# Last output chunk of each attention stage parted by batches; the gated output bias goes into the residual on GpSimd

**Profile.** The page is one execution under the profiler, slowest core; times in us unless marked ns, Lnnn a source line. Parts: engine busy times, 40 slices in busy tenths (PEclk is TensorE's granted clock), DMA queues, the critical chain, the costliest instruction groups (busy, mean ns, idle before and its releaser), DMA issues. The chain is left out here.

```text
span 1244.9 us, 28580 instructions
## 1 busy us (share of the span) xinstructions
PE 975.1 (78%) x9932; PEld 495.1 (40%) x9932; DVE 847.0 (68%) x1711; ACT 657.4 (53%) x1301; POOL 474.3 (38%) x623
## 2 busy tenths in 40 slices
PE   3788676898389999999778886290788678876997
PEld 2444454455234434444332335170444432333342
DVE  5788637886668667676678966163788669943453
ACT  2277312585255555555427961170288327964886
POOL 4126101563245555555512731405004103312886
PEclk9899868799689999999987995595889978996999
DMA  7662004210044444444254100311531051102332
GB/s 217 218 214 83 1 1 136 62 48 2 1 121 131 129 134 121 133 125 131 74 178 147 37 2 5 91 53 45 183 94 37 2 172 37 36 2 43 102 95 69
DMA packets 111900, 109.31 MB, mean 88 GB/s; under 512 B 16251, under 2 KB 87107, under 8 KB 110883
## 3 DMA queue, kind: packets, MB, share of 16 engines
q1 hardware_dynamic: 109476, 104.57, 28.1%
q0 software_dynamic: 1024, 2.10, 0.6%
q10 hardware_dynamic: 1280, 1.05, 0.4%
HBM read 83.83 MB, written 23.53 MB: 86 GB/s over the span
## 5 line engine op out<-in xcount | busy, mean ns | idle before, releaser
L839 ACT ACTIVATE work<-ps 128x384 f32<-128x384 f32 (+1 forms) x640 | 301.4, 533 | 126.1 <-PE ps L680 79.8
L943 DVE TENSOR_REDUCE bmax<-ps 128x6 f32<-128x768 f32 (+1 forms) x320 | 332.9, 1055 | 35.7 <-PE ps L658 22.9
L1758 POOL TENSOR_TENSOR work<-Ks,work 128x512 f16<-128x512 f32 x196 | 226.8, 1157 | 165.0 <-ACT work L1846 159.8
L1771 PE MATMUL ps<-ao,wf 128*128 128x512 f16 x984 | 247.9, 384 | 7.8 <-DVEq L1870 4.3
L1894 DVE TENSOR_TENSOR Ks<-ps,Qs 128x512 f32<-128x512 f32 x192 | 132.7, 691 | 53.6 <-ACT ps L1838 42.4
L705 PE MATMUL ps<-work,V 128*18 128x256 f32 (+1 forms) x2560 | 161.1, 364 | 0.9 <-ACT work L839 0.9
L1787 PE MATMUL ps<-work,wf 128*128 128x512 f16 x588 | 159.3, 380 | 2.5 <-POOL work L1758 2.5
L669 PE MATMUL ps<-Qs,Ks 32*128 32x256 f16 x640 | 136.1, 289 | 15.6 <-DVE bmax L943 10.2
L1771 PEld LDWEIGHTS ps<-ao,wf 128*128 (+1 forms) x984 | 88.8, 99 | 140.3 <-issue 44.3
L1838 ACT ACTIVATE work<-ps 128x512 f32<-128x512 f32 x132 | 78.8, 597 | 114.8 <-PE ps L1771 112.8
L984 POOL TENSOR_SCALAR mx<-bmax 128x16 f16<-128x16 f32 x80 | 20.3, 254 | 298.2 <-DVE bmax L949 174.0
(11 more groups left out here) (260 smaller groups left out, 1481.3 us busy)
## 6 DMA issues: line engine op xcount, KB each, us to landing
Qs<-scrC SPq DMA_DIRECT2D x256, 128.0 KB, 3.0
Qs<-scrQ SPq DMA_DIRECT2D x40, 256.0 KB, 3.1
Ks<-scrK SPq DMA_DIRECT2D x40, 256.0 KB, 3.3
Qs<-scrC SPq DMA_DIRECT2D x32, 256.0 KB, 3.2
scrK<-work SPq DMA_DIRECT2D x60, 128.0 KB, 2.1
scrQ<-work SPq DMA_DIRECT2D x60, 128.0 KB, 2.6
Qs<-mxT SPq DMA_DIRECT2D x320, 1.0 KB
wf<-in_L_w SPq DMA_DIRECT2D x4, 896.0 KB, 4.7
```

Of the source, the lines that this page charges most:

```text
L839: act.activation(prob[:, g % PROBS, 0:W1], ps[:, ring_bank("score", g), 0:W1], ACT.Exp, scale=float(att["dk"]) ** -0.5).then_inc(exped, 1)
L943: dve.tensor_reduce(bmax[:, n // 4 % 2, 2 * (n % 4):2 * (n % 4) + 2, 0:NB], ps[:, b0:b0 + 2, 0:W1].rearrange("p i (n w) -> p i n w", n=NB) ...
L1758: pool.tensor_tensor(hparts[:, (m + r) % 4, 1, :], weighted(m + r), hparts[:, (m + r) % 4, 0, :], ALU.subtract).then_inc(second, 1)
L1771: ins = pe.matmul(out, weight_parts(which, wpart, j), xh[:, xpart, c * CH:(c + 1) * CH], start=(i == 0), stop=(i == 2))
```

**Timings so far.**

| | us |
|---|---|
| median of 3 runs | 1249.05 |
| lowest, highest | 1245.17, 1252.75 |
| profiled execution, its own time | 1246.67 |
| its span | 1244.9 |

**Task.**

```python
# layer l = 0..3, a = l; g = tanh(g_xattn)
out = merge_heads(softmax(q k^T / sqrt(dk) + mask) v)      # (8, 256, 128)
y = out @ Wo + bo                                          # layer 0: rows masked by q before bo is added
x = x + g[l] * y
# then the expert block normalises x: (x - mean) / sqrt(var + 1e-5)
# fifth attention: y = out @ o_w + o_b, no gate and no residual here
```

**Patch.** The output goes in five chunks instead of four: tiles 0-4, 4-8, 8-12, 12-14 (batch 6, at step 75) and 14-16 (batch 7, at step 80). Except in the fifth attention, GpSimd multiplies the output bias by the gate once and adds it to x in the fill, a chunk after VectorE has normalised that chunk. `add_output` is then one VectorE operation a chunk, x = y * gate + x (in the first attention one a tile, with gate times row mask as its factor). The statistics of chunks 2 and 3 are taken one chunk later than they were: after the next chunk's copy.

```diff
--- before.py
+++ after.py
@@ -131,6 +131,7 @@
         keep = sb("keep", [P, T], BF16)
         qkeep = sb("qkeep", [P, NT])
         gate = sb("gate", [P, 8])
+        qgate = sb("qgate", [P, NT])
         Vz = sb("V", [P, NT, VW + 2 * VW * H])
         V = Vz[:, :, VW:].rearrange("p t (h w) -> p t h w", w=2 * VW)
         stats = sb("stats", [P, NT, 6])
@@ -459,16 +460,20 @@
     return early if early < NPAIR else max(LEAD + 8 * b + 12, NPAIR)
 
 
+OUT_TILES = [(0, 4), (4, 8), (8, 12), (12, 14), (14, 16)]
+NOUT = len(OUT_TILES)
+
+
 def out_step(c):
 
-    return NPAIR + 4 * c if c < 3 else turn_step(NB8 - 1) + 1
+    return NPAIR + 4 * c if c < 3 else NPAIR + 11 if c == 3 else turn_step(NB8 - 1) + 1
 
 
 def ring_places():
 
 
     rows_at, turn_at, out_at, place = {}, {}, {}, 0
-    for s in range(out_step(3) + 1):
+    for s in range(out_step(NOUT - 1) + 1):
         if s < NPAIR:
             rows_at[s] = place
             place += 1
@@ -476,7 +481,7 @@
             if s == turn_step(b) and s >= NPAIR:
                 turn_at[b] = place
                 place += 1
-        for c in range(4):
+        for c in range(NOUT):
             if s == out_step(c):
                 out_at[c] = place
                 place += 1
@@ -484,7 +489,7 @@
 
 
 ROWS_AT, TURN_AT, OUT_AT = ring_places()
-STEPS = out_step(3) + 2
+STEPS = out_step(NOUT - 1) + 2
 EARLY = min(TURN_AT)
 
 
@@ -536,8 +541,8 @@
     projected, high, low, low_masked, kept = (
         sem(f"p{a}_{k}") for k in ("projected", "high", "low", "low_masked", "kept"))
     written = [sem(f"p{a}_written{k}") for k in range(4)]
-    v_projected, v_copied, bias_made, bias_written = (
-        sem(f"p{a}_{k}") for k in ("v_projected", "v_copied", "bias_made", "bias_written"))
+    v_projected, v_copied, bias_made, bias_written, bias_added = (
+        sem(f"p{a}_{k}") for k in ("v_projected", "v_copied", "bias_made", "bias_written", "bias_added"))
 
     loaded = [sem(f"a{a}_loaded{k}") for k in range(4)]
     rows_done, rows_read = sem(f"a{a}_rows_done"), sem(f"a{a}_rows_read")
@@ -723,24 +728,24 @@
 
             def turn_output(c):
 
-                item = OUT_AT[c]
-                late = [TURN_AT[b] + 1 for b in range(2 * c, 2 * c + 2) if b >= EARLY]
-                pe.wait_ge(divided, min(2 * c + 2, EARLY))
+                item, (t0, t1) = OUT_AT[c], OUT_TILES[c]
+                late = [TURN_AT[b] + 1 for b in range(t0 // 2, t1 // 2) if b >= EARLY]
+                pe.wait_ge(divided, min(t1 // 2, EARLY))
                 pe.wait_ge(rows_read, max([item - 1] + late))
-                for k in range(4):
-                    t = 4 * c + k
-                    ins = pe.transpose(ps[:, 2 * (item % 2), k * P:(k + 1) * P], ao[:, t * D:(t + 1) * D], ident[:])
+                for t in range(t0, t1):
+                    ins = pe.transpose(ps[:, 2 * (item % 2), (t - t0) * P:(t - t0 + 1) * P], ao[:, t * D:(t + 1) * D],
+                                       ident[:])
                 ins.then_inc(o_turned, 1)
 
             def project_output(c):
 
-                bank = 2 * (OUT_AT[c] % 2) + 1
+                bank, (t0, t1) = 2 * (OUT_AT[c] % 2) + 1, OUT_TILES[c]
                 pe.wait_ge(o_copied, c + 1)
                 if own:
-                    ins = pe.matmul(ps[:, bank, :], w("o"), ao[:, c * CH:(c + 1) * CH], start=True, stop=True)
+                    ins = pe.matmul(ps[:, bank, 0:(t1 - t0) * P], w("o"), ao[:, t0 * P:t1 * P], start=True, stop=True)
                 else:
-                    for k in range(4):
-                        ins = pe.matmul(ps[:, bank, k * P:(k + 1) * P], ao[:, c * CH + k * P:c * CH + (k + 1) * P], w("o"),
+                    for t in range(t0, t1):
+                        ins = pe.matmul(ps[:, bank, (t - t0) * P:(t - t0 + 1) * P], ao[:, t * P:(t + 1) * P], w("o"),
                                         start=True, stop=True)
                 ins.then_inc(o_projected, 1)
 
@@ -783,7 +788,7 @@
                 for b in range(NB8):
                     if n == turn_step(b):
                         turn_sums(b)
-                for c in range(NC):
+                for c in range(NOUT):
                     if n == out_step(c):
                         turn_output(c)
                     if n == out_step(c) + 1:
@@ -908,33 +913,42 @@
 
             def copy_turned(c):
 
+                t0, t1 = OUT_TILES[c]
                 dve.wait_ge(o_turned, c + 1)
-                dve.tensor_copy(ao[:, c * CH:(c + 1) * CH], ps[:, 2 * (OUT_AT[c] % 2), :]).then_inc(o_copied, 1)
+                dve.tensor_copy(ao[:, t0 * P:t1 * P], ps[:, 2 * (OUT_AT[c] % 2), 0:(t1 - t0) * P]).then_inc(o_copied, 1)
 
             def add_output(c):
 
+                t0, t1 = OUT_TILES[c]
                 dve.wait_ge(o_projected, c + 1)
-                y = ps[:, 2 * (OUT_AT[c] % 2) + 1, :]
+                y = ps[:, 2 * (OUT_AT[c] % 2) + 1, 0:(t1 - t0) * P]
                 if own:
-                    dve.tensor_scalar(xnT[:, c * CH:(c + 1) * CH], y, cols[:, C_OFF["o", 4]:C_OFF["o", 4] + 1], None,
+                    dve.tensor_scalar(xnT[:, t0 * P:t1 * P], y, cols[:, C_OFF["o", 4]:C_OFF["o", 4] + 1], None,
                                       ALU.add).then_inc(rows_read, 1)
                     return
-                bo = rows[:, R_OFF["o", a]:R_OFF["o", a] + D]
-                fresh = ao[:, c * CH:(c + 1) * CH]
+                if c == 0:
+                    dve.wait_ge(bias_added, NC)
                 if a == 0:
-                    for k in range(4):
-                        t = 4 * c + k
-                        ins = dve.scalar_tensor_tensor(fresh[:, k * D:(k + 1) * D], y[:, k * P:(k + 1) * P],
-                                                       st["qkeep"][:, t:t + 1], bo, ALU.mult, ALU.add)
+                    for t in range(t0, t1):
+                        xt = x[:, t * D:(t + 1) * D]
+                        ins = dve.scalar_tensor_tensor(xt, y[:, (t - t0) * P:(t - t0 + 1) * P],
+                                                       st["qgate"][:, t:t + 1], xt, ALU.mult, ALU.add)
                 else:
-                    ins = dve.tensor_tensor(fresh.rearrange("p (t d) -> p t d", t=4),
-                                            y.rearrange("p (t d) -> p t d", t=4),
-                                            bc(bo.rearrange("p (o d) -> p o d", o=1), [P, 4, D]), ALU.add)
+                    xc = x[:, t0 * D:t1 * D]
+                    ins = dve.scalar_tensor_tensor(xc, y, st["gate"][:, a:a + 1], xc, ALU.mult, ALU.add)
                 ins.then_inc(rows_read, 1)
+
+            def output_statistics(c):
+
+                if own:
+                    return
                 dve.drain()
-                xc = x[:, c * CH:(c + 1) * CH]
-                dve.scalar_tensor_tensor(xc, fresh, st["gate"][:, a:a + 1], xc, ALU.mult, ALU.add)
-                added_chunk(nc, st, dve, c, s_var)
+                for t in range(*OUT_TILES[c]):
+                    dve.bn_stats(st["stats"][:, t, :], x[:, t * D:(t + 1) * D])
+                if c == 2:
+                    variance(nc, st, dve, FIRST_TILES, s_var)
+                if c == NOUT - 1:
+                    variance(nc, st, dve, LAST_TILES, s_var)
 
             for n in range(STEPS):
                 if n < NPAIR:
@@ -957,11 +971,16 @@
                 for b in range(EARLY, NB8):
                     if n == turn_step(b):
                         divide(b)
-                for c in range(NC):
+                for c in range(NOUT):
                     if n == out_step(c):
                         copy_turned(c)
+                for c in range(NOUT):
+                    if c > 2 and n == out_step(c):
+                        output_statistics(c - 1)
                     if n == out_step(c) + 1:
                         add_output(c)
+                        if c in (0, 1, NOUT - 1):
+                            output_statistics(c)
 
         @block.gpsimd
         def _(pool):
@@ -971,6 +990,17 @@
                     pool.wait_ge(high, p + 1)
                     pool.tensor_tensor(parts[:, p % 4, 1, :], kf[:, PARTS[p][1], :], parts[:, p % 4, 0, :],
                                        ALU.subtract).then_inc(low_masked, 1)
+            if not own:
+                gated = sums[:, 0].rearrange("p c j w -> p (c j w)")[:, 0:D]
+                pool.tensor_scalar(gated, rows[:, R_OFF["o", a]:R_OFF["o", a] + D], st["gate"][:, a:a + 1], None, ALU.mult)
+                if a == 0:
+                    pool.tensor_scalar(st["qgate"][:], st["qkeep"][:], st["gate"][:, a:a + 1], None, ALU.mult)
+                pool.drain()
+                for c in range(NC):
+                    xc = x[:, c * CH:(c + 1) * CH].rearrange("p (t d) -> p t d", t=4)
+                    pool.wait_ge(s_xn, c + 1)
+                    pool.tensor_tensor(xc, xc, bc(gated.rearrange("p (o d) -> p o d", o=1), [P, 4, D]),
+                                       ALU.add).then_inc(bias_added, 1)
```

**Predicted.** The prediction took a serial chain through the last 512-column chunk, ending each of five attention stages, as the bound: 3.0 + 3 x 2.4 + 1.8 = 12.0 us, less 1.2, net 10.8, giving 1238.5 us, between 1233 and 1245.

**After the run.** Change in run time: -0.9%.

The change took 1237.36 us (median of 8 runs, 1231.94 to 1241.07) against 1249.91 us for the kernel before (8 runs, 1244.7 to 1253.95): a ratio of 0.991, 95% interval 0.989 to 0.993. Ratios here are taken over the fast runs (one of the 23 runs of the kernel before in the second comparison was a slow one) and are not the quotient of the two medians. The profiled execution spans 1235.7 us against 1244.9. VectorE's busy time fell from 847.0 to 837.7 us, GpSimd's rose from 474.3 to 497.4.

The account below looks back on a forecast made before the run.

Parts of the forecast that it names:

- Main cause: End of each attention stage: a last chunk of 256 columns and one addition shorten the serial chain, 12.0 us in sum.
- VectorE's halves: Last chunk in a stage like the fourth: half off the 0.69 us copy and half off the 0.87 us statistics.
- The single addition: Last chunk in a stage like the fourth: one addition of about 0.4 us replaces those of 0.69 and 0.75.
- The projection's half: Last chunk's projection halves: from 1.16 us in the fourth attention, 2.08 in the last; the first had 1.77.
- the net 1.55 forecast: Fifth attention's tail: about 1.8 us less by halved projection, copy and addition, against 0.25 charged for the small chunk.
- The statistics of tiles 12 and 13: End of a gated attention: these statistics move into VectorE's wait for the last projection, which was 1.25 us.
- The small chunk in front: Before the last division: one more copy and addition on VectorE, charged at 0.25 us a stage, 1.2 in all.
- GpSimd's additions: First fill: four additions need 4.6 us, within 7.26 us idle before the first maxima, so should cost nothing.
- The strongest way to the other side: Fill and last division: GpSimd's additions and the extra chunk cost 3 us over four stages, giving 1251 us; slower 0.04.

Follow-up runs that it names:

- the second comparison: The unaltered change run again, beside the change with VectorE's old two additions and the kernel before, on one chip: 1239.63 us, ratio 0.9935.

**Why the prediction was right, with terms that missed.**

**The time.** Forecast were 10.8 us less, and 1238.5 us; measured were 1237.4 in the first comparison (0.991, interval 0.989 to 0.993, some 11 us less) and 1239.6 in a second one (0.9935, interval 0.991 to 0.996, some 8 us less).

**Main cause, as forecast.** Each attention ended in a serial chain on one chunk of 512 columns: transpose, copy, project, two additions, statistics, during which the engines took turns. With a last chunk of 256 columns and one addition the chain is shorter. By the traces the five tails, from the copy of chunk 0 to the end of the stage, sum to 126.15 us before and 115.56 after, 10.59 us less, and to 115.49 in a second execution. The division of the last batch comes 1.7 us later in sum, the work behind it is 12.9 us shorter. The forecast had 12.0 less and 1.2 against it.

**That 10.59 meets 10.8 is in part luck.** TensorE's granted clock was higher in four of the five tails in the trace after the change than in the one trace before (0.93, 0.94, 0.97 and 1.00 against 0.89, 0.86, 0.92 and 0.91; in the fourth 0.93 against 1.00). Work on the last chunk shows what that was worth. At the full level its projection took 1.16 us before (1.12 in the fifth attention) and takes 0.71 now (0.70); its transposes took 0.63 and take 0.41. What the five tails took above that is 3.2 us before (0.6, 0.9, 0.1, 0 and 1.0 in the projections, 0.5 in the transposes) and 0.9 us after (0.5, 0.2, 0, 0.3 and 0, all in the projections). So my estimate of what the change itself is worth in the tails, at the same clock, is 8.4 us. In the fifth tail this count gives 1.3 us of clock, and a kernel whose code is there the same as before measured 1.29. Whether the kernel before meets the low level more often at these places, its one trace can't tell.

**VectorE's halves were forecast too small.** Copy and statistics were put at half, 0.35 and 0.43 us; they take 0.42 and 0.48. From 512 to 256 columns the copy fell from 0.69 to 0.42 and the addition from 0.75 to 0.48, so some 0.15 and 0.2 us of each don't shrink with the width. The single addition was put at 0.4 and took 0.48. The Trainium skill, "VectorE: DVE Perf Modes", section on the TRN2 errata, states (N + 151) / 0.96 ns for an fp32 tensor_tensor of N columns, 691 for 512; by that, 256 columns make an estimate of 424. The traces agree, though one input here lies in PSUM: 0.69 us for the addition of 512 columns before, and 0.42 for the one of 256 in the kernel with the parted chunk and the old additions.

**The projection's half was no fixed sum.** This is the term that was most wrongly sized. In the fourth attention it was forecast to fall from 1.16 to 0.58 us; it took 0.99 there, and 0.71 in a second execution of the same kernel. For the first and the fifth the forecast halved 1.77 and 2.08 us, which held time at the low level of the clock: the window of the 2.08 us shows 0.50, half speed. The fifth projection, unchanged, took 1.12 us in another kernel at a clock of 1.00, so that halving the chunk is worth 0.4 us there and not 1.04. In the trace 2.08 became 0.70, and the fifth tail 2.36 us shorter instead of the net 1.55 forecast: 1.07 by the change, 1.29 by the clock. In the first attention 1.77 became 1.17. TensorE has just waited for VectorE ahead of the projection of 0.71 us as well as of that of 2.08, so that wait alone does not tell them apart.

**One piece that the sum left out, and one that it had.** Four transposes of 0.63 us became two of 0.41, which helps. The statistics of tiles 12 and 13 moved into the wait for the projection, as forecast: in the fourth attention VectorE still waits 0.50 us behind them, so that all of their 0.49 us is hidden. With the statistics put right behind each addition again the kernel took 1244.6 us (0.9978, interval 0.9953 to 1.0003); its last divisions came 0.5 to 0.6 us later in three attentions, and its tails were 4.4 us longer, 1.9 of them by the clock in a stretch with the same code.

**The small chunk in front.** It was charged with 0.25 us in every attention. The last division came 0.39, 0.57, 0.35 and 0.41 us later after the last sums in the gated attentions, and 0.01 in the fifth, which has no statistics. The mechanism, VectorE being busy with the small chunk when the last sums are there, is the one named; the size was low in four and high in one.

**GpSimd's additions cost nothing that the runs can tell, as forecast.** They took 4.95 us in the first fill and ended 1.19 us before the first maxima; with them left out, which leaves the output bias out of the four gated attentions, the kernel took 1240.8 us and was no faster. The four gated fills, from the first normalisation to the first maxima, summed to 90.7 and 91.4 us with them and to 90.2 without. The Trainium skill, "GPSIMD Engine Reference", section 1, says that GpSimd shares its SBUF interfaces with VectorE, and that they contend where VectorE's instruction is in a 2-port mode or has two inputs in SBUF. Beside the additions no such wait shows: in the second fill each of them began behind a normalisation, and VectorE's next operation, which ran beside one and has one input in PSUM, took 0.74 or 0.75 us with or without it. The most that shows is in the fourth fill, where the first normalisation took 1.17 us beside GpSimd's multiplication of the bias, in two traces of the change, and 1.11 without it.

**What the sum could not see: in time, the two halves are not worth their shares.** The chunk parted with the old two additions measured 0.9992 (interval 0.9964 to 1.0019) and again 1.0026 (1.0 to 1.0053): nothing gained, where the forecast's terms leave it more than half of the gain, and where its own tails are 6.0 us shorter, about 4 at the same clock by the count above. GpSimd's bias with the chunk whole measured 0.9982 (0.9956 to 1.0008), with gated tails 3.9 us shorter. Together they measure 0.991 and 0.9935. In the tails, at the same clock, the halves do nearly add up: about 4 and 3.6 us against 8.4 together. What the parted chunk alone lacks against the change shows in them too: without the short addition the small chunk's second operation stands in front of the last division, about 0.5 us, and once more at the end, about 0.5 us, 4.6 to 4.8 us over four attentions. But the traces don't explain why those 4 us gained nothing. The mean time less the tails of the trace is 1120 to 1125 us for every other kernel, and 1128 and 1129 for the parted chunk alone.

**What stays open.** Those 3 to 9 us lie outside the tails, if the tails of the other executions are like the traced ones, and there the parted chunk alone has the code of the kernel before; what differs in the traces there is the granted clock. One stage, the long one between the second and the third attention, took 308.46 and 308.73 us in both of its traces, against 305.77 before and 305.99 and 305.60 for the change; but it took 308.48 in the change without GpSimd's additions as well, which was no slower. The last expert stage of each, as the profile's windows show it (start and end, length, busy us and instructions of PE, PEld, DVE, ACT, POOL, granted clock, DMA share, GB/s). Before, the change, GpSimd's bias alone, and the parted chunk alone in two executions:

```profile
1122.61:1244.90 122.29, 103.91 (x472) 45.25 (x472) 54.04 (x99) 86.26 (x143) 78.43 (x68) 0.90 0.29 79
```

```profile
1111.50:1235.70 124.20, 105.49 (x472) 45.94 (x472) 54.08 (x100) 86.51 (x143) 78.48 (x68) 0.89 0.28 77
```

```profile
1115.12:1234.80 119.68, 101.31 (x472) 42.67 (x472) 54.04 (x99) 86.28 (x143) 78.42 (x68) 0.93 0.29 80
```

```profile
1125.92:1253.40 127.48, 108.54 (x472) 46.70 (x472) 54.05 (x100) 86.46 (x143) 78.44 (x68) 0.86 0.28 75
```

```profile
1117.61:1242.10 124.49, 105.17 (x472) 45.68 (x472) 54.09 (x100) 86.46 (x143) 78.46 (x68) 0.89 0.31 77
```

The same 472 matmuls take 119.68 us at a mean granted clock of 0.93 and 127.48 at 0.86: 8 us, as much as the change brings; and the change itself had 127.18 us at 0.86 in its second execution. Whether the parted chunk alone meets the lower clock by where its stages begin, or by chance even over 22 runs, no run here tells; two executions with a trace are too few for it.

**The strongest way to the other side** was that GpSimd's additions and the extra chunk eat the gain at 3 us a stage. The first cost nothing that could be measured; the second cost 0.35 to 0.57 us a gated stage at the last division.

**What to carry to other kernels.**

At the end of a stage, where engines take turns on one last piece, cut that piece down to what really depends on the last input, and do in the waits of the chain what isn't needed for it; but count what the piece brought forward puts in front of the next step on its engine: a second addition of half a us, here in front of the division and again behind the projection, cost 4.6 of the 10.6 us by which the tails had become shorter. Read a term of such a sum at the clock that it will run at: half of a projection of 2.08 us was worth 0.4. Additions that only need an early value can go to an idle engine long before. When parts of a change are tried alone, the tails of one trace can be shorter by 6 us and the kernel no faster: judge by both.

**What was not expected of the hardware.**

Executions of one kernel differ by more than this change. On one chip 25 executions of the kernel before ran from 1240.79 us (mean granted clock 0.877) to 1257.96 us (0.862). The mean clock goes with the time only loosely: another of them took 1251.34 us at 0.878. The clock goes between two levels, 1.2 and 2.4 GHz; these numbers are means over a stretch. The Trainium skill, "TensorE: Matmul & The Clock Gate", Part 1, says that the number of matmuls at the low level varies from run to run of the same kernel. The runs agree: the five tails of the change summed to 115.56 and 115.49 us in two executions, but the last expert stage took 124.20 us in the one and 127.18 in the other.
